# Decoder layer: the mask of cross attention added by VectorE instead of TensorE, and five fillers instead of ten ahead of y's transposes

## What was changed

The mask leaves TensorE: VectorE adds `mb` while it moves the scores to SBUF, frees the bank with that instruction, takes the maxima out of SBUF and subtracts them there, one more instruction for each unit. ScalarE's exponentials wait for the last of them (`c_less`). The bf16 identity is no longer made. The fillers ahead of y's transposes are five. In self attention the division of pair 13 is put ahead of the last `low`.

```diff
-WARM_FIRST, WARM_KEYS, WARM_REST, WARM_OUT = 5, 12, 18, 10
+WARM_FIRST, WARM_KEYS, WARM_REST, WARM_OUT = 5, 12, 18, 5
...
             def scores_cross(u):
...
                 if u == 0:
-                    pe.wait_ge(fixed, 2)
                     pe.wait_ge(ctx_hi, len(context_parts))
                     pe.wait_ge(ctx_lo, len(context_parts))
                 ring_wait(pe, c_free, u, 1)
-                pe.matmul(psU, idb[:], bc(mb[:, t, :], 1, NH), start=True, stop=False)
                 for i in range(2):
                     g = 2 * gp + i
                     q = [p[:, g, t * P:(t + 1) * P] for p in qT]
-                    mm = products(psU[:, R * i:R * i + R, :], three(q, [p[:, g] for p in kB]), first=False, last=(i == 1))
+                    mm = products(psU[:, R * i:R * i + R, :], three(q, [p[:, g] for p in kB]))
                 mm.then_inc(c_full, 1)
...
             def exps_cross(u):
...
-                act.wait_ge(c_free, u + 1)
+                act.wait_ge(c_less, u + 1)
                 act.activation(sc[:, u % 2], sc[:, u % 2], ACT.Exp, scale=exp_scale[:, t:t + 1]).then_inc(p_ready, 1)
...
             def less_max(u):
                 dve.wait_ge(c_full, u + 1)
-                ch.link(dve.tensor_reduce(nmax[:, u % 2, :], psU, AX.X, ALU.max, negate=True))
                 if u >= 2:
                     dve.wait_ge(x_full, x_place["p", u - 2, 0] + 1)
-                dve.tensor_tensor(sc[:, u % 2], psU, bc(nmax[:, u % 2, :], 2, C), ALU.add).then_inc(c_free, 1)
+                dve.tensor_tensor(sc[:, u % 2], psU, bc(mb[:, u // GP, :], 1, NH), ALU.add).then_inc(c_free, 1)
+                dve.wait_ge(c_free, u + 1)
+                ch.link(dve.tensor_reduce(nmax[:, u % 2, :], sc[:, u % 2], AX.X, ALU.max, negate=True))
+                dve.tensor_tensor(sc[:, u % 2], sc[:, u % 2], bc(nmax[:, u % 2, :], 2, C), ALU.add).then_inc(c_less, 1)
...
+                if step == STEPS - 1:
+                    divide(HP - 3)
                 if h >= 3 and c == 2:
                     divide(h - 3)
                 if step == MASK_AT:
                     dve.wait_ge(mask_in, 16)
                     dve.tensor_scalar(mb[:], mk[:], -MASKED, MASKED, ALU.mult, ALU.add)
-                    dve.tensor_copy(idb[:], idf[:]).then_inc(fixed, 1)
...
             low(HP - 1, NT - 1)
-            for h in range(HP - 3, HP - 1):
-                divide(h)
+            divide(HP - 2)
```

More of the change, by code:

```diff
@@ L879, in attend_and_finish @@
         idf = keep["id32"]
-        idb = sb("idb", [P, P], BF16)
         rank = sb("rank", [P, E], F32)
@@ L959, in attend_and_finish @@
         q_full, q_hi = sem("q_full"), sem("q_hi")
-        c_full, c_free, p_ready, rest_ready = sem("c_full"), sem("c_free"), sem("p_ready"), sem("rest_ready")
+        c_full, c_free, c_less, p_ready, rest_ready = sem("c_full"), sem("c_free"), sem("c_less"), sem("p_ready"), sem("rest_ready")
         v_full, v_free = sem("v_full"), sem("v_free")
```

## What the kernel has to compute

```python
def _L0_xattn_ref(q, k, v, w_q, w_k, w_v, w_out, mask):      # 32 heads of 32, 8 key groups, 4 heads to a group
    ...
    scores = jnp.einsum('bghnd,bgsd->bghns', query, key) / D_HEAD ** 0.5
    scores = jnp.where(mask, scores, jnp.finfo(scores.dtype).min)      # mask (512, 64), the same for all heads
    attention = jax.nn.softmax(scores, axis=-1)
    out = jnp.einsum('bghns,bgsd->bghnd', attention, value)
    out = out.transpose(0, 3, 1, 2, 4).reshape(b, n, D_MODEL)
    return out @ w_out.T
...
x = x + _L0_attn_ref(_layernorm(x), ...)
x = x + _L0_xattn_ref(_layernorm(x), ctx_4096, ctx_4096, ..., mask)
x = x + _L0_ffn_ref(_layernorm(x), ...)
```

## The kernel as it stood

| | |
|---|---|
| median of 3 runs | 246.07 us (245.65 to 246.08) |
| the profiled execution | 245.72 us |
| its span, slowest core (core 1) | 243.9 us |
| spans of cores 0 to 7 | 239.8, 243.9, 243.2, 242.6, 239.9, 243.6, 240.6, 241.2 us |
| mean granted clock of cores 0 to 7 | 0.991, 0.986, 0.984, 0.986, 1.000, 0.986, 1.000, 0.986 |
| busy: TensorE, VectorE, ScalarE, GpSimd | 211.8, 192.6, 149.3, 139.4 us |
| 180 to 200 us (cross attention): TensorE, VectorE busy | 20.00 of 20.00, 13.00 |
| 200 to 218 us: TensorE, VectorE busy | 18.00 of 18.00, 10.80 |

### Its profile

The page is one execution under the profiler, slowest core; times in us unless marked ns, Lnnn a source line. Parts: engine busy times, 40 slices in busy tenths (PEclk is TensorE's granted clock), DMA queues, the critical chain, the costliest instruction groups (busy, mean ns, idle before and its releaser), DMA issues.

```text
span 243.9 us, 5577 instructions; the slowest of 8 cores (239.8 to 243.9 us)
## 1 busy us (share of the span) xinstructions
PE 211.8 (87%) x2200; PEld 138.9 (57%) x2200; DVE 192.6 (79%) x387; ACT 149.3 (61%) x243; POOL 139.4 (57%) x186
## 2 busy tenths in 40 slices
PE   4703899999789699899999987999989999998984
PEld 2202748344444256577776656458989885665651
DVE  0699986999699698999988898877977545585864
ACT  2063896843678989979888968654356554233120
POOL 0062833648699999674686785422889739003130
PEclk9999999999999889999999999799999999999999
DMA  4999999600298620353443099570000000000004
GB/s 107 287 341 324 326 320 337 234 0 0 67 293 251 258 86 8 88 150 114 110 154 88 3 254 324 137 322 3 4 0 3 3 0 3 0 0 4 0 3 173
DMA packets 11614, 31.57 MB, mean 129 GB/s; under 512 B 4162, under 2 KB 4546, under 8 KB 10948
## 3 DMA queue, kind: packets, MB, share of 16 engines
q1 hardware_dynamic: 11008, 31.07, 40.5%
q10 hardware_dynamic: 580, 0.14, 0.3%
HBM read 30.14 MB, written 1.05 MB: 128 GB/s over the span
## 4 chain that ended last, share of the span: by engine, by line
PE 44%; DVE 17%; ACT 9%; issue 3%; DVEq 0%; ACTq 0%
PE a_psO L1194 10%; PE a_psM L1194 5%; DVE a_nm L1689 4%; DVE a_lo L1693 4%; PE a_psM L1101 3%; PE a_psM L1220 3%; PE a_psS L1129 3%; ACT a_pt L1440 2%; PE a_psC L1194 2%; ACT a_junk L1451 2%; PE a_psC L1163 2%; PE a_psS L108 1%; PE a_psS L1265 1%; DVE a_pt L1741 1%; ACT a_st L1423 1%
## 5 line engine op out<-in xcount | busy, mean ns | idle before, releaser
L1623 POOL TENSOR_TENSOR a_lo<-a_pt 128x512 f16<-128x512 f32 x40 | 45.0, 1143 | 13.8 <-ACT a_pt L1440 13.6
L1689 DVE TENSOR_REDUCE a_nm<-a_psM 128x1 f16<-128x512 f32 x60 | 39.5, 686 | 7.9 <-PE a_psM L1101 7.7
L1440 ACT ACTIVATE a_pt<-a_psS 128x512 f32<-128x512 f32 x64 | 36.6, 586 | 9.3 <-PE a_psS L1129 9.2
L1129 PE MATMUL a_psS<-a_st 97*128 97x512 f16 x64 | 24.7, 386 | 3.3 <-ACT a_pt L1440 1.5
L1145 PE MATMUL a_psO<-heads,a_pt 128*128 128x32 f16 x256 | 25.5, 178 | 1.1 <-issue 1.1
L1144 PE MATMUL a_psO<-heads,a_pt 128*128 128x33 f16 x256 | 25.8, 179 | 0.3 <-DVE xt L1701 0.3
L1146 PE MATMUL a_psO<-heads,a_lo 128*128 128x33 f16 x256 | 25.5, 178 | 0.0
L1144 PEld LDWEIGHTS a_psO<-heads,a_pt 128*128 128x128 bf16 x256 | 22.0, 98 | 5.4 <-issue 0.9
L1101 PE MATMUL a_psM<-a_st 96*128 96x512 f16 x60 | 22.8, 388 | 1.8 <-DVE a_nm L1689 1.2
L1145 PEld LDWEIGHTS a_psO<-heads,a_pt 128*128 128x128 bf16 x256 | 21.0, 98 | 4.4 <-issue 0.3
L1146 PEld LDWEIGHTS a_psO<-heads,a_lo 128*128 128x128 f16 x256 | 20.8, 96 | 1.2 <-issue 1.2
(11 more groups left out here) (303 smaller groups left out, 662.7 us busy)
## 6 DMA issues: line engine op xcount, KB each, us to landing
p_raw_q<-wqT SPq DMA_DIRECT2D x8, 512.0 KB, 21.2
a_raw<-woT SPq DMA_DIRECT2D x8, 512.0 KB, 3.9
xt<-x SPq DMA_DIRECT2D x4, 512.0 KB, 9.0
Wo<-wo_nat SPq DMA_DIRECT2D x4, 512.0 KB, 20.2
a_raw<-wq SPq DMA_DIRECT2D x4, 512.0 KB, 6.6
a_pt<-wout SPq DMA_DIRECT2D x4, 512.0 KB, 7.3
a_raw<-wout SPq DMA_DIRECT2D x3, 512.0 KB, 11.8
p_nat_k<-wk_nat SPq DMA_DIRECT2D x1, 1024.0 KB, 12.5
```

The costliest lines, as they stand in the source:

```text
L1129: pe.matmul(psS[step % 2][:], st[0:97, g % ST_RING, 0, c * P:(c + 1) * P], st[0:97, g % ST_RING, 1 + pr, :], start=True, stop=True).then_i ...
L1440: act.activation(pt[:, h % 3, c, :], psS[step % 2][:], ACT.Exp).then_inc(s_free, 1)
L1623: ins = pool.tensor_tensor(lo[:, h % 3, c, :], pt[:, h % 3, c, :], pt_hi[h % 3][:, c, :], ALU.subtract)
L1689: dve.tensor_reduce(nm[:, g % 2, t, pr:pr + 1], bank_of(w)[0][:], AX.X, ALU.max, negate=True).then_inc(m_free, 1)
```

## A guess before measuring

TensorE was taken to bound cross attention, with VectorE close in units 5 to 7. Fillers -0.7, mask's matmul -0.7, late units +1.3 and units 1 and 2 +0.9 gave +0.8: 246.9 us, 8 in 10 within 245.0 and 248.4.

## Timing with the edit

The kernel now needs 2.1% more time.

The change makes the kernel slower: 250.47 us (250.10 to 251.37) against 245.86 us before on the same chip, a ratio of 1.0212 (95% interval 1.0179 to 1.0244), +4.6 us. Ratios in this document leave out the few executions in which the cores of one die ran long at a lower granted clock. The spans of the cores are 246.2 to 248.7 us.

A forecast was written before the change was run, and what follows sets the result against it.

The forecast's parts named there:

- One more instruction of some 0.65 us: Cross attention, each unit: VectorE gets one more instruction of some 0.65 us, estimated from the reduction's 0.69.
- With 0.3 to 0.8 us of slack: +0.9: Units 1 and 2, VectorE and ScalarE nearly full: exponentials, z's low parts and first division come 0.65 later, +0.9 us.
- Units 5 to 7, 3 x 0.44 = +1.3: Late cross attention: att's transposes wait for the new instruction, less 0.21 by which scores come sooner, +1.3 us.
- The mask's matmul, 0.21 us a unit: Cross attention on TensorE: removing it gains in units 3, 4 and once before, -0.7 us; unit 0's is off the path.
- The fillers, -0.7: Ahead of y's transposes: five instead of ten gain 0.9 us on core 1, nothing on core 2; -0.7 for the slowest.
- The moved division, 0: Self attention, last pair: changes nothing, since its weighing waits for both instructions in either order.
- a way to lose more: From the fillers into Wo's projection: fewer fillers leave TensorE's clock lowered there; no size given.

## Review

### Why the prediction was wrong

The prediction was 246.9 us (245.0 to 248.4), +0.8 us, and the kernel took 250.47, +4.6 (ratio 1.0212). The direction was right; the time lies outside the range. The main cause of the loss is the instruction that VectorE has more in each unit of cross attention, priced too low twice: it waits for GpSimd, and even without a wait it sits in a chain with less slack than was read. One of the two alone doesn't explain the miss: with the waits gone the kernel was still 3.2 us slower than before (248.45 against 245.27 us), where +0.8 was forecast. The loop of cross attention (from VectorE's first instruction on the scores to the last transposes of `att`) grew from 45.9 to 51.4 us: -1.4 by the matmul that went, +4.1 by the third instruction at 0.7 us, +2.8 by its waits. The prediction's terms for it add up to +1.5.

- **"One more instruction of some 0.65 us": this step failed.** Its price came from the reduction, which read PSUM and took 0.69 us. The new subtraction takes both inputs from SBUF, and it took 0.86, 2.13, 1.81, 1.49, 1.06, 0.78, 0.69 and 0.69 us in units 0 to 7; those of units 0 to 4 ended 0.54 to 0.55 us behind a GpSimd subtraction that was running when they began. With the same three instructions reading PSUM it took 0.69 us everywhere and the loop fell to 48.6 us; with GpSimd's subtractions replaced by memsets it took 0.69 us from unit 1 on and the loop fell to 48.8. No memset ran beside it, so whether GpSimd's writes alone would hold it up isn't shown. The Trainium skill, page "SBUF — State Buffer", section "Who interferes with whom", says that a VectorE instruction with two SBUF inputs contends with a GpSimd instruction that reads SBUF, and that the order of issue decides who waits. This case agrees in both orders: 2.39 us in place of 0.69 where VectorE came second, and 2.66 us in place of 2.13 for GpSimd where VectorE came first by 0.04 us. The two orders were measured in the kernel before with its second instruction made to read two constant tiles in SBUF. Of 3.99 us of waits 2.8 were on the path, nearly all in units 0 to 2.
- **"With 0.3 to 0.8 us of slack: +0.9" in units 1 and 2: this term was mis-sized.** The prediction counted +0.9 us there, and -0.2 for the matmul, so +0.7. With the three instructions reading PSUM, so without any waits, the stretch that holds the scores of units 0 to 2 grew by 1.6 us, from 11.2 to 12.7. Its chain moved off TensorE and onto VectorE and ScalarE. Three more instructions are 2.16 us there (0.72 from one start to the next, not 0.65). Of these only 0.6 fell into slack against the kernel before, and 0.3 against the kernel before without the mask's matmul. Waits on top of that count in full. In units 3 and 4 TensorE stayed on the path and the waits fell into slack.
- **Units 5 to 7, 3 x 0.44 = +1.3: right, a little small.** They gave +0.58, +0.51 and +0.50 us, with the chain from the scores through three VectorE instructions and the division to the transposes; 0.08 of the first is a wait.
- **The mask's matmul, 0.21 us a unit: right.** The prediction took it off in three earlier units (-0.7) and inside the 0.44 of units 5 to 7 (3 x 0.21), some 1.3 us in all. Left out alone, in the kernel before, it took 1.39 us off the loop.
- **The fillers, -0.7: neither shown nor excluded.** Five fillers alone in the kernel before gave a ratio of 0.9992 (0.9964 to 1.0020), from 0.9 us faster to 0.5 us slower. The reading of core 1 was right, ten fillers at a lowered clock (0.58 granted over 152.7 to 156.4 us) held its transposes back, and with five no core's transposes waited for fillers. But on some cores the fall of the clock then comes during Wo's projection, where sixteen matmuls took 5.3 us in place of 3.6. The prediction named this as a way to lose more; in the changed kernel it happened on one core (core 2, granted clock 0.59 from 154 to 158 us), and that isn't the slowest. The fillers aren't the loss either: ten fillers put back into the changed kernel gave 1.0237 against 1.0212.
- **The moved division, 0: right as far as the traces show.** No run isolates it, nor the identity copy that went. In the chains of waits of the slowest cores, VectorE's last two `low` and the division of pair 13 take 1.84 us until the last pair's weighing in the changed kernel, 148.55 to 150.39, and 1.89 before, 148.29 to 150.18.

The loop grew by 5.5 us and the time by 4.6. On the slowest cores of the two profiles VectorE's y began 0.5 us sooner, the way from y to the loop was 1.0 us shorter (22.90 and 21.89 us), the loop took 5.5 us more and what lies behind it 0.8 us more, which makes the 4.8 us between their spans (243.9 and 248.7). The 1.0 us is what the fillers had held y's transposes back by on that core (1.66 us behind the start of y, and 0.63 now). But cores start the loop up to 4 us apart within one profile, and only the loop's part is the same on all of them. So how much of the median is the fillers' stays open.

### What to carry to other kernels

Before pricing a new VectorE instruction by its neighbours, compare where the inputs lie: here a second input in SBUF made the instruction wait for GpSimd's running subtraction. Look for instructions of one form whose time varies within the trace of before. Here two pairs of z tiles do, on core 1:

```profile
163.57 1.00 DVE L1741 TENSOR_SCALAR a_pt<-xt,mv,seed 128x512 f32<-128x512 f32 x2
...
171.86 3.55 DVE L1741 TENSOR_SCALAR a_pt<-xt,mv,seed 128x512 f32<-128x512 f32 x2
```

From 171.44 us on GpSimd ran its 128x1024 instructions, and at 163.6 only some of 128x1. That they made the second pair long is likely, but no run shows it: this is another instruction, with one large input.

And when TensorE is busy throughout a stretch, count the slack of the second chain unit by unit, since an instruction on it costs nothing until the slack is gone and everything after that.

### What the runs showed of the hardware

A VectorE tensor_tensor of 128x512 f32 with both inputs in SBUF that finds GpSimd inside a tensor_tensor of 128x1024 isn't slowed in proportion: it ends 0.54 to 0.55 us behind GpSimd's end, less than the 0.69 us that it takes alone. In the other order, with VectorE's instruction ahead by 0.18, 0.04 and 0.13 us, GpSimd's 2.13 us became 2.50, 2.66 and 2.55. A VectorE tensor_tensor with one SBUF input took 0.69 us in all eight units, though in five of them it began inside the same GpSimd instruction, and so did the reduction out of SBUF.
